# Attention steps of a transformer block on one core: other work goes one item behind each head, and the query and key projections are parted

## The chip, the cores and the metric

One core of a Trainium2 chip runs the whole block as one program. The time is what the device takes for one execution, in microseconds; three runs of the kernel before gave 964.37, 965.12 and 965.25 us, median 965.12 us. One more execution was profiled: it took 964.48 us, of which the profile's span is 962.8 us.

The engines are TensorE (PE; PEld are its weight loads), VectorE (DVE), ScalarE (ACT), GpSimd (POOL) and SyncE (SP), which here only issues DMAs.

## The reference

```python
# x: (32, 256, 128); 16 heads of depth 8; 8 experts, 2 chosen per token, hidden size 512
x = x + attention(layernorm(x))      # q, k, v, softmax(q k' / sqrt(8)) v, concat @ wo + bo
x = x + ffn(layernorm(x))            # router softmax, top 2, relu(x w)^2 w', and one shared expert
```

## The kernel before

The program has two parts. For 32 batch elements ("batches") of 256 tokens it does the attention and the routing; then it runs the experts tile by tile. The change touches the first part alone, some 570 us of the span.

**Steps.** The first part is a software pipeline written out by hand. Step t (from FIRST = -3 to DRAIN - 1 = 33) has 16 slots, one for each head h. In slot h every engine works for several batches at once: TensorE computes the scores of head h of batch t (`scores`, L643, into one of three PSUM banks `ps_s`) and, in the same breath, the transposed scores of head h of batch t-2 (`scoresT`, L666, into one of two banks `ps_st`); VectorE takes the row maxima of batch t (`row_max`, L1050); ScalarE takes the exponentials of batch t-2 (`exp`, L877). Scores of head h wait until the maximum that last used the same bank is taken, `scoresT` until the exponentials two heads before are.

**Other work.** In given slots stand items for the other batches: transposes, the projections, the product with the values (`pv`, L677, in eight parts), the residual, statistics for the two layer norms. In every fourth pair of steps VectorE also has 33 slots with a small operation of the routing (`link`), about one in each slot. Each engine executes its own list in order, so the place in the list decides what waits for what. Before the change ScalarE and VectorE do the items of slot h first and `exp` or `row_max` of the slot last; TensorE does some items ahead of the scores and some behind.

**The way of q and k.** The scores are made exact enough by splitting q and k into three bfloat16 parts. For batch b = t+2, in step t:

- TensorE projects both ahead of the scores of slot 12 (`project_qk`, L624 and L625) into the bank `ps_turn`
- ScalarE writes the first part (`q_hi`, L863) in slot 12
- VectorE subtracts it (`qk_left`, L1045) in slot 13
- ScalarE writes the second part (`qk_mid`, L916) in slot 14
- GpSimd writes the third (`qk_lo`, L563)
- SyncE waits for `qk_lo`, stores all parts to DRAM with six DMAs (L431, L434), waits until they have landed, and loads them back with four DMAs in the stacked layout that the matmuls read (L413, tiles `place` and `k_place`); behind these it loads an x batch (L383) and copies the transposed maxima into the same stack (L422)
- the first scores of batch b, in slot 0 of step b, wait for these four loads (`stacked`), and the first transposed scores of that slot for the maxima's copy (`m_stacked`)

So batch b is projected in step b-2, stored and loaded during step b-1, and used from the start of step b.

GpSimd's list in a step is: scatter rows of an old batch to DRAM (`scatter`, four indirect DMAs), normalise batch t+3, `qk_lo`, normalise the output of batch t-3.

Of the kernel before, what the change touches and what calls it, by code (L numbers as in the profile page):

```python
# [28 lines left out]
def build(nc, x, wq, wk, wv, wo, bo, router_w, w_fc, w_proj, shared_fc, shared_proj, out):  # L29
# [73 lines left out]
    with ExitStack() as ctx:  # L103
# [394 lines left out]
        def _(pool):  # L498
# [107 lines left out]
        def _(pe):  # L606
# [134 lines left out]
            def step(t):  # L741
                on = {d: 0 <= t + d < B for d in (2, 1, 0, -1, -2, -3, -4)}
                for h in range(H):
                    if h == 0 and on[2]:
                        xnT_use(t)
                    if h == 3 and on[1]:
                        project_v(t)
                    if h == 12 and on[2]:
                        project_qk(t)
                    if h == 5 and on[-1]:  # L750
                        maxT(t)
                    if h == 7 and on[-4]:
                        xn2T_use(t)
                    if h == 8 and on[-3]:
                        concT_use(t)
                    if h == 10 and on[-3]:
                        project_o(t)
                    if on[0]:
                        scores_free(t, h)
                    if on[-2]:  # L760
                        scoresT_free(t - 2, h)
                    for q in range(QB):
                        if on[0]:
                            scores(t, h, q)
                        if on[-2]:
                            scoresT(t - 2, h, q)
                    for k in range(QB):
                        if h == 1 + k and on[-3]:
                            pv(t - 3, G - 1, k)
                        if h - k in (5, 9, 13) and on[-2]:  # L770
                            pv(t - 2, (h - k) // 4 - 1, k)
                    if h == 10 and on[-4]:
                        route(t)
                    if h == 10 and t % U == 1 and 0 <= (t - 9) // U < GROUPS:
                        count((t - 9) // U)
                    if h == 4 and on[-3]:
                        oT(t - 3)

            def turn_rows(j):
                wait(pe, rows_loaded[j % V], 16 * (j // V + 1))  # L780
# [71 lines left out]
        def _(act):  # L852
# [94 lines left out]
            def step(t):  # L947
                on = {d: 0 <= t + d < B for d in (2, 1, 0, -1, -2, -3, -4)}
                if t == 1:
                    act.wait_ge(shared_loaded, 32)  # L950
                    act.activation(sfc_parts[:, 0, :], fc_sb[:, :], ACT.Copy).then_inc(sfc_hi_ready, 1)
                for h in range(H):
                    if h == 0 and on[2]:
                        xnT_copy(t)
                    if h == 3 and on[1]:
                        v_copy(t)
                    if h == 3 and on[-3]:
                        o_copy(t - 3, OG - 1)
                    if h == 5 and on[-1]:
                        mT_copy(t)  # L960
                    if h == 11 and t % U == 1 and 0 <= (t - 9) // U < GROUPS:
                        counts_copy((t - 9) // U)
                    if h == 11 and on[-4]:
                        logits_copy(t)
                    if h == 11 and on[-2]:
                        o_copy(t - 2, 0)
                    if h == 7 and on[-4]:
                        xn2T_copy(t)
                    if h == 8 and on[-3]:
                        concT_copy(t)  # L970
                    if h == 12 and on[2]:
# [40 lines left out]
        def _(dve):  # L1012
# [236 lines left out]
                                  ALU.mult).then_inc(y_kept, 1)  # L1249

            def step(t):
                on = {d: 0 <= t + d < B for d in (3, 2, 0, -1, -3)}
                if t == 1:
                    route_constants()
                    dve.wait_ge(sfc_hi_ready, 1)
                    dve.tensor_tensor(sfc_parts[:, 1, :], fc_sb[:, :], sfc_parts[:, 0, :],
                                      ALU.subtract).then_inc(sfc_ready, 1)
                for h in range(H):
                    for g, n in links_at(t, h):
                        link(g, n)  # L1260
                    if h < 4 and on[-1]:
                        split_max(t, h)
                    if h == 5 and on[-3]:
                        reciprocals(t - 3)
                    if h == 6 and on[-3]:
                        normalise(t - 3)
                    if h == 13 and on[2]:
                        qk_left(t)
                    if h == 10 and on[3]:
                        stats_in(t + 3)  # L1270
                    if h == 11 and on[3]:
                        mean_variance(stats1, stats1_done, mv1, mv1_ready, xn1_ready, t + 3)
                    if h == 11 and on[-3]:
                        residual(t - 3)
                    if h == 12 and on[-3]:
                        stats_out(t - 3)
                    if on[0]:
                        row_max(t, h)
                if on[-3]:
                    mean_variance(stats2, stats2_done, mv2, mv2_ready, xn2_ready, t - 3)  # L1280

            for t in range(FIRST, DRAIN):
                step(t)
# [89 lines left out]
```

## Time and profile before

| | us |
|---|---|
| median of three runs | 965.12 |
| profiled execution | 964.48 |
| its span | 962.8 |

| engine | busy us | share of the span |
|---|---|---|
| TensorE | 882.2 | 92% |
| VectorE | 740.9 | 77% |
| ScalarE | 579.8 | 60% |
| GpSimd | 510.1 | 53% |

Busy time of TensorE counts the pipelined ends of matmuls, so a share near 95% can be a full engine. The clock that TensorE was granted is in the column PEclk of a table by stretches: 1.00 is 2.4 GHz, 0.50 is 1.2 GHz. The first scores matmul of step 0 starts at 27.22 us, the last row maximum of step 31 ends at 531.94 us.

### The profile page before, as it was taken

How to read it: one execution, taken by the hardware profiler on the slowest of the kernel's cores; microseconds unless marked ns; L12 is line 12 of the kernel's file. 1: busy time of each engine (PE TensorE's matmuls, PEld its weight loads, DVE VectorE, ACT ScalarE, POOL GpSimd, SP SyncE). 2: the span in 40 equal slices, each digit the busy share in tenths (PEclk: the TensorE clock that was granted, in tenths of full speed). 3: DMA queues.
4: the chain of work that ended last, by engine and by line, in shares of the span. 5: the costliest groups of instructions: out<-in, count | busy, mean ns of one | idle time of the engine just before them, and what ended most of it. 6: DMA issues, size and time to landing. Idle time of an engine off the chain costs nothing.

```text
span 962.8 us, 22324 instructions
## 1 busy us (share of the span) xinstructions
PE 882.2 (92%) x7696; PEld 571.1 (59%) x7696; DVE 740.9 (77%) x1786; ACT 579.8 (60%) x1164; POOL 510.1 (53%) x657
## 2 busy tenths in 40 slices
PE   2789999999898999999989988999999999999995
PEld 1334444444443444444434347799999999999985
DVE  2779989899998898989998437777777777777673
ACT  2157877687776777867777643345555454545541
POOL 5132433466665665656653426505555555555497
PEclk9569999899999999999999769899999999999998
DMA  5646354545454545453542002525555554554286
GB/s 124 140 91 146 98 121 106 125 117 137 120 133 118 136 121 133 116 138 101 147 109 63 26 12 75 172 66 166 156 156 169 146 173 147 166 150 143 65 276 218
DMA packets 108692, 123.28 MB, mean 128 GB/s; under 512 B 13798, under 2 KB 81510, under 8 KB 108582
## 3 DMA queue, kind: packets, MB, share of 16 engines
q1 hardware_dynamic: 99494, 102.70, 40.6%
q0 software_dynamic: 9088, 19.15, 6.4%
q8 instruction: 64, 1.05, 0.5%
q14 instruction: 46, 0.38, 0.1%
HBM read 69.91 MB, written 51.00 MB: 126 GB/s over the span
## 4 chain that ended last, share of the span: by engine, by line
PE 70%; DVE 12%; issue 5%; POOL 5%; ACT 4%; DMA 2%; SPq 1%; POOLq 0%; DVEq 0%
PE ps_o L677 13%; PE ps_s L643 11%; PE ps_s L801 10%; DVE neg_max L1050 6%; PE ps_st L817 6%; PE ps_o L817 5%; PE ps_turn L817 5%; PE ps_st L801 3%; PE ps_turn L689 2%; PE ps_shared L632 2%; POOL row_place L598 2%; PE ps_shared L712 2%; DVE qk_place L1045 2%; PE ps_shared L783 2%; PE ps_o L723 2%
## 5 line engine op out<-in xcount | busy, mean ns | idle before, releaser
L1050 DVE TENSOR_REDUCE neg_max<-ps_s 128x2 f32<-128x512 f32 x512 | 342.1, 684 | 62.6 <-PE ps_s L643 57.3
L877 ACT ACTIVATE prob_place<-ps_st 128x512 f32<-128x512 f32 x512 | 293.4, 600 | 68.7 <-PE ps_st L666 64.8
L643 PE MATMUL ps_s<-k_place,place 48*128 48x256 bf16 x1024 | 192.0, 286 | 36.7 <-DVE neg_max L1050 20.4
L589 POOL DMA_INDIRECT pair_rows<-x_place,mark_row x156 | 149.7, 960 | 140.9 <-DVE mark_row L1237 76.9
L666 PE MATMUL ps_st<-place,k_place 51*128 51x256 bf16 x1024 | 190.6, 283 | 2.4 <-ACT prob_place L877 2.4
L677 PE MATMUL ps_o<-prob_place,v_aug 128*32 128x256 f32 x2048 | 174.0, 414 | 0.7 <-ACT prob_place L877 0.7
L945 ACT ACTIVATE k_place<-prob_place 128x512 f32<-128x512 f32 x148 | 93.2, 631 | 124.4 <-DVE prob_place L1220 116.1
L643 PEld LDWEIGHTS ps_s<-k_place,place 48*128 48x128 bf16 x1024 | 63.9, 96 | 154.0 <-DVE neg_max L1050 96.0
L544 POOL DMA_INDIRECT slot_rows<-row_place,choice_row x128 | 126.0, 984 | 38.6 <-issue 31.8
L1220 DVE TENSOR_SCALAR prob_place<-ps_s 128x512 f32<-128x512 f32 x165 | 113.5, 691 | 10.2 <-PE ps_s L801 5.4
L527 POOL TENSOR_TENSOR rstd<-mv,eps_sb 128x2 f32<-128x2 f32 x64 | 12.7, 198 | 199.3 <-DVE mv L1038 196.1
L801 PE MATMUL ps_s<-xT_parts,fc_parts 128*128 128x512 f32 x351 | 90.2, 401 | 0.0
L945 ACT ACTIVATE prob_place<-prob_place 128x512 f32<-128x512 f32 x72 | 45.4, 631 | 58.5 <-DVE prob_place L1220 54.1
L677 PEld LDWEIGHTS ps_o<-prob_place,v_aug 128*32 128x32 f32 x2048 | 41.5, 111 | 59.1 <-issue 37.0
L666 PEld LDWEIGHTS ps_st<-place,k_place 51*128 51x128 bf16 x1024 | 62.0, 95 | 14.1 <-ACT prob_place L877 9.9
L801 PEld LDWEIGHTS ps_s<-xT_parts,fc_parts 128*128 128x128 f32 x351 | 63.1, 189 | 11.6
L563 POOL TENSOR_TENSOR qk_place<-qk_place 128x512 bf16<-128x512 f32 x32 | 37.0, 1156 | 56.6 <-ACT qk_place L916 56.6
L1210 DVE TENSOR_TENSOR fc_parts<-place,fc_parts 128x512 fp32r<-128x512 f32 x39 | 27.0, 692 | 44.5 <-ACT fc_parts L936 44.5
L817 PE MATMUL ps_o<-place,prob_place 128*128 128x128 f32 x416 | 48.6, 275 | 0.0
L817 PE MATMUL ps_turn<-place,k_place 128*128 128x128 f32 x416 | 48.6, 275 | 0.0
L817 PE MATMUL ps_st<-place,k_place 128*128 128x128 f32 x416 | 48.6, 275 | 0.0
L817 PEld LDWEIGHTS ps_turn<-place,k_place 128*128 128x128 f32 x416 | 47.5, 192 | 0.1
(163 smaller groups left out, 1451.1 us busy)
## 6 DMA issues: line engine op xcount, KB each, us to landing
k_parts<-qk_place SPq DMA_DIRECT2D x96, 128.0 KB
place<-q_parts SPq DMA_DIRECT2D x64, 192.0 KB, 3.8
k_place<-k_parts SPq DMA_DIRECT2D x64, 192.0 KB, 4.3
place<-slot_rows SPq DMA_DIRECT2D x39, 272.0 KB, 3.3
place<-in_w_fc SPq DMA_DIRECT2D x39, 256.0 KB, 3.1
place<-in_w_proj SPq DMA_DIRECT2D x39, 256.0 KB, 2.7
row_place<-pair_rows SPq DMA_DIRECT2D x32, 256.0 KB, 3.4
q_parts<-qk_place SPq DMA_DIRECT2D x32, 192.0 KB
```

Of the source, the lines that this page charges most:

```text
L544: pool.indirect_dma_start(out=slot_rows, out_offset=bass.IndirectOffsetOnAxis(choice_row[:, b // U % 2, r, at:at + 1], 0), in_=rows[:, b % ...
L563: pool.tensor_tensor(qk_parts[:, b % 2, 2, :, :], qk_rest[:, :, :], qk_parts[:, b % 2, 1, :, :], ALU.subtract).then_inc(qk_lo_ready, 1)
L589: pool.indirect_dma_start(out=pair_rows, out_offset=bass.IndirectOffsetOnAxis(mark_row[:, j % V, q:q + 1], 0), in_=y[:, j % V, q, :], in_o ...
L643: done = pe.matmul(ps_s[S_BANK[h]][:, q, :], q_stack[part, b % U, h // 2, q * P:(q + 1) * P], k_stack[part, b % U, h // 2, :], start=True, ...
L666: done = pe.matmul(ps_st[h % 2][:, k, :], k_stack[part, b % U, g // 2, k * P:(k + 1) * P], q_stack[part, b % U, g // 2, :], start=True, st ...
L677: last = pe.matmul(ps_o[32 * j:32 * j + 32, 0:S], v_aug[:, b % U, k, 4 * g + j, second:second + 2, :].rearrange("p a c -> p (a c)"), probs ...
L801: last = pe.matmul(ps_h[f][:, :], weights, xT_parts[:, b % V, a, :], start=n == 0, stop=n == len(PRODUCTS) - 1)
L817: last = pe.matmul(ps_y[b % V][:, q, :], hid[b % V][:, f, q * P:(q + 1) * P], proj_sb[:, f, :] if j is None else proj[:, j % V, f, :], sta ...
L877: act.activation(probs[:, other(h) % 8, :, :], ps_st[h % 2][:, :, :], ACT.Exp, scale=SCALE).then_inc(exp_done, 1)
L945: act.activation(hid[b % V][:, f, :], relu[:, f % 2, :], ACT.Square).then_inc(hid_done, 1)
L1050: dve.tensor_reduce(neg_max[:, b % 2, :, h], ps_s[S_BANK[h]][:, :, :], AX.X, ALU.max, negate=True).then_inc(max_done, 1)
L1220: dve.tensor_scalar(relu[:, f % 2, :], ps_h[f][:, :], 0.0, None, ALU.max).then_inc(relu_done, 1)
```

## The change

Behind `row_max` and `exp` of a slot, and behind the scores, now stand the other items, on all three engines. A table AT gives the slot of each; some items move by one to two slots, and the eight parts of `pv` get slots of their own. The projection of q stands behind the scores of slot 12, that of k behind those of slot 14. `q_hi` follows in slot 14, `qk_left` in slot 0 of the next step, `qk_mid` in slot 1 of it. GpSimd's list becomes: normalise batch t+3, normalise the output of batch t-3, `qk_lo`, scatter.

```diff
+    AT = {"xnT": 0, "v": 3, "oT": 4, "mT": 5, "xn2T": 7, "concT": 9, "route": 10, "count": 10, "wo": 12, "q": 12, "k": 14}
+    PV_AT = [(5, 7), (9, 10), (13, 15), (1, 2)]
@@ gpsimd
             for t in range(FIRST, DRAIN):
+                normalise_in(t + 3)
+                normalise_out(t - 3)
+                qk_lo(t + 2)
                 scatter(t - 10)
-                normalise_in(t + 3)
-                qk_lo(t + 2)
-                normalise_out(t - 3)
@@ tensor
-            def project_qk(t):
+            def project_q(t):
                 b = t + 2
                 wait(pe, shared_free, shared_after(t, "xnT"))
                 wait(pe, conc_ready, b - 4)
+                wait(pe, qk_rest_ready, b)
                 pe.matmul(ps_qk[:, 0, :], wq_sb[:, :], xnT[:, b % 2, :], start=True, stop=True)
+
+            def project_k(t):
+                b = t + 2
                 pe.matmul(ps_qk[:, 1, :], wk_sb[:, :], xnT[:, b % 2, :], start=True, stop=True,
                           skip_group_check=True).then_inc(qk_done, 1)
...
@@ scalar
-                    if h == 12 and on[2]:
-                        q_hi(t)
                     if on[-2]:
                         exp(t - 2, h)
-                    if h == 14 and on[2]:
-                        qk_mid(t)
+                    if h == AT["xnT"] and on[2]:
+                        xnT_copy(t)
+                    if h == 1 and on[1]:
+                        qk_mid(t - 1)
...
+                    if h == AT["k"] and on[2]:
+                        q_hi(t)
@@ vector
                 for h in range(H):
+                    if on[0]:
+                        row_max(t, h)
                     for g, n in links_at(t, h):
                         link(g, n)
-                    if h < 4 and on[-1]:
-                        split_max(t, h)
+                    if h == 0 and on[1]:
+                        qk_left(t - 1)
+                    if 1 <= h < 5 and on[-1]:
+                        split_max(t, h - 1)
...
-                    if h == 13 and on[2]:
-                        qk_left(t)
```

On TensorE, between the route matmuls of slot 10 and the start of the next step, the list before is (`ps_turn` is the bank of q and k, `ps_s`, `ps_st` the scores, `ps_shared` with `wo_sb` the output projection):

```order
L723 MATMUL ps_o<-router_sb,xn2T_all 128x8 x2
L643 MATMUL ps_s2<-k_place,place 128x256
L666 MATMUL ps_st1<-place,k_place 128x256
L643 MATMUL ps_s2<-k_place,place 128x256
L666 MATMUL ps_st1<-place,k_place 128x256
L624 MATMUL ps_turn<-qk_place,wq_sb 128x256
L625 MATMUL ps_turn<-qk_place,wk_sb 128x256
L643 MATMUL ps_s0<-k_place,place 128x256
L666 MATMUL ps_st0<-place,k_place 128x256
```

And now, from slot 12 on:

```order
L651 MATMUL ps_s0<-k_place,place 128x256
L674 MATMUL ps_st0<-place,k_place 128x256
L720 MATMUL ps_shared<-wo_sb,concT 128x128 x2
L629 MATMUL ps_turn<-qk_place,wq_sb 128x256
L651 MATMUL ps_s1<-k_place,place 128x256
L674 MATMUL ps_st1<-place,k_place 128x256
L651 MATMUL ps_s1<-k_place,place 128x256
L674 MATMUL ps_st1<-place,k_place 128x256
L685 MATMUL ps_o<-prob_place,v_aug 32x256 x4
L651 MATMUL ps_s2<-k_place,place 128x256
L674 MATMUL ps_st0<-place,k_place 128x256
```

The k projection (L633) follows only behind the scores that end this piece, two slots behind that of q.

On VectorE the end of a step before: the bank `ps_s1` of slot 15 comes last, and `qk_left` (`qk_place<-ps_turn,qk_place`) stands three maxima ahead of it.

```order
L1031 BN_STATS stats2<-x1_all 128x6 x2
L1050 TENSOR_REDUCE neg_max<-ps_s0 128x2
L1045 TENSOR_TENSOR qk_place<-ps_turn,qk_place 128x512
L1050 TENSOR_REDUCE neg_max<-ps_s1 128x2
L1050 TENSOR_REDUCE neg_max<-ps_s2 128x2
L1050 TENSOR_REDUCE neg_max<-ps_s1 128x2
L1038 BN_AGGR mv2<-stats2 128x2 x2
```

And now; the `ps_s0` below is slot 0 of the next step:

```order
L1042 BN_STATS stats2<-x1_all 128x6 x2
L1061 TENSOR_REDUCE neg_max<-ps_s2 128x2
L1049 BN_AGGR mv2<-stats2 128x2 x2
L1061 TENSOR_REDUCE neg_max<-ps_s1 128x2
L1061 TENSOR_REDUCE neg_max<-ps_s0 128x2
L1056 TENSOR_TENSOR qk_place<-ps_turn,qk_place 128x512
L1061 TENSOR_REDUCE neg_max<-ps_s1 128x2
```

`qk_left` has moved behind the first row maximum of the next step, which reads scores of the next batch.

On GpSimd a step before, from the normalised input on (`qk_place<-qk_place` is `qk_lo`, `slot_rows` the scatter):

```order
L533 TENSOR_TENSOR qk_place<-centred1,rstd1 128x256
L556 TENSOR_TENSOR x_place<-x_place,bo_sb 128x256
L563 TENSOR_TENSOR qk_place<-qk_place 128x512
L527 TENSOR_TENSOR rstd2<-mv2,eps_sb 128x2
L528 TENSOR_TENSOR centred2<-x1_all,mv2 128x256
L531 TENSOR_TENSOR rstd2<-rstd2,minus_half 128x2
L533 TENSOR_TENSOR row_place<-centred2,rstd2 128x2x128
L544 DMA slot_rows<-row_place,choice_row 70144x136 x4
```

And now:

```order
L537 TENSOR_TENSOR qk_place<-centred1,rstd1 128x256
L560 TENSOR_TENSOR x_place<-x_place,bo_sb 128x256
L531 TENSOR_TENSOR rstd2<-mv2,eps_sb 128x2
L532 TENSOR_TENSOR centred2<-x1_all,mv2 128x256
L535 TENSOR_TENSOR rstd2<-rstd2,minus_half 128x2
L537 TENSOR_TENSOR row_place<-centred2,rstd2 128x2x128
L567 TENSOR_TENSOR qk_place<-qk_place 128x512
L548 DMA slot_rows<-row_place,choice_row 70144x136 x4
```

`qk_lo` stands behind the second normalisation, directly ahead of the scatter. SyncE's list is the same as before.

## Rows read from the trace of the kernel before

**Rows 1.** The page, part 1: busy us, share of the span, instructions.

```profile
PE 882.2 (92%) x7696; PEld 571.1 (59%) x7696; DVE 740.9 (77%) x1786; ACT 579.8 (60%) x1164; POOL 510.1 (53%) x657
```

**Rows 2.** Steps 25 to 28: length, busy PE PEld DVE ACT POOL, clock, DMA share.

```profile
419.97:437.82 17.85, 16.40 (x173) 7.55 (x173) 15.64 (x50) 12.33 (x28) 9.89 (x15) 0.90 0.47 113
437.82:453.80 15.98, 14.54 (x157) 6.73 (x158) 14.00 (x36) 12.15 (x27) 9.35 (x15) 1.00 0.50 128
453.80:469.04 15.24, 14.54 (x158) 6.75 (x158) 13.60 (x33) 12.04 (x27) 9.82 (x15) 1.00 0.50 133
469.04:484.75 15.71, 14.54 (x158) 6.74 (x158) 15.01 (x44) 12.13 (x28) 10.29 (x15) 1.00 0.43 121
```

**Rows 3.** Waits from 100 to 540 us: who waited for whom, us, times, longest.

```profile
PEld ps_s L643 <- DVE neg_max L1050: 72.7, 137, 1.9
```

**Rows 4.** SyncE's own waits from 100 to 500 us.

```profile
SPq L431 <- POOL qk_place L563: 171.8, 25, 9.9
SPq L413 <- DMA k_parts<-qk_place: 38.9, 25, 2.9
```

**Rows 5.** Timeline, end of step 27: start, us, instruction, idle before it.

```profile
465.97 0.28 PE L643 MATMUL ps_s<-k_place,place 48*128 48x256 bf16 x1
466.40 0.69 DVE L1050 TENSOR_REDUCE neg_max<-ps_s 128x2 f32<-128x512 f32 x1 [0.30 <-PE ps_s L643]
467.01 0.68 DVE L1045 TENSOR_TENSOR qk_place<-ps_turn,qk_place 128x512 f32<-128x512 f32 x1
467.61 1.88 DVE L1050 TENSOR_REDUCE neg_max<-ps_s 128x2 f32<-128x512 f32 x3
468.25 0.62 ACT L916 ACTIVATE qk_place<-qk_place 128x512 bf16<-128x512 f32 x1
468.95 1.16 POOL L563 TENSOR_TENSOR qk_place<-qk_place 128x512 bf16<-128x512 f32 x1 [1.62 <-ACT qk_place L916]
```

**Rows 6.** SyncE's timeline: steps 27, 24 and 23 from their stores on.

```profile
454.89 1.45 SPq L431 DMA_DIRECT2D q_parts<-qk_place  x3
461.87 0.42 SPq L413 DMA_DIRECT2D k_place<-k_parts  x1
...
405.36 1.46 SPq L431 DMA_DIRECT2D q_parts<-qk_place  x3
411.18 0.42 SPq L413 DMA_DIRECT2D k_place<-k_parts  x1
...
390.12 3.17 SPq L431 DMA_DIRECT2D q_parts<-qk_place  x3
397.90 0.42 SPq L413 DMA_DIRECT2D k_place<-k_parts  x1
```

**Rows 7.** One line's answer (L413, four loads): landing in steps 27, 24, 23.

```profile
DMA to landing us min/median/max: 3.2/4.1/4.7
...
DMA to landing us min/median/max: 3.4/4.2/5.0
...
DMA to landing us min/median/max: 3.2/4.1/5.2
```

**Rows 8.** Steps 0 to 3, columns as in rows 2.

```profile
27.22:39.99 12.77, 10.89 (x42) 4.40 (x42) 10.87 (x21) 2.13 (x4) 3.78 (x6) 0.50 0.53 119
39.99:53.53 13.54, 11.62 (x45) 4.63 (x44) 12.47 (x34) 2.37 (x5) 3.87 (x7) 0.50 0.58 130
53.53:70.25 16.72, 15.68 (x125) 5.80 (x125) 11.77 (x26) 11.10 (x22) 2.90 (x7) 0.63 0.47 105
70.25:84.58 14.33, 13.67 (x152) 6.02 (x152) 13.44 (x31) 11.49 (x25) 3.88 (x7) 1.00 0.52 123
```

**Rows 9.** Stretches around two falls of TensorE's clock, columns as in rows 2.

```profile
287.80:291.20 3.40, 2.33 (x31) 0.77 (x26) 3.40 (x11) 2.89 (x7) 1.72 (x2) 1.00 0.00 0
291.20:294.60 3.40, 3.40 (x25) 0.98 (x26) 3.11 (x12) 1.52 (x3) 3.02 (x5) 0.51 0.53 156
178.60:185.40 6.80, 6.57 (x44) 3.12 (x46) 4.17 (x14) 2.92 (x7) 5.14 (x7) 0.50 0.66 187
```

More of the change, by code:

```diff
@@ L767, in step @@
                     for k in range(QB):
-                        if h == 1 + k and on[-3]:
+                        if h == PV_AT[G - 1][k] and on[-3]:
                             pv(t - 3, G - 1, k)
-                        if h - k in (5, 9, 13) and on[-2]:
-                            pv(t - 2, (h - k) // 4 - 1, k)
-                    if h == 10 and on[-4]:
+                        for n in range(G - 1):
+                            if h == PV_AT[n][k] and on[-2]:
+                                pv(t - 2, n, k)
+                    if h == AT["xnT"] and on[2]:
+                        xnT_use(t)
+                    if h == AT["v"] and on[1]:
+                        project_v(t)
+                    if h == AT["oT"] and on[-3]:
+                        oT(t - 3)
+                    if h == AT["mT"] and on[-1]:
+                        maxT(t)
+                    if h == AT["xn2T"] and on[-4]:
+                        xn2T_use(t)
+                    if h == AT["concT"] and on[-3]:
+                        concT_use(t)
+                    if h == AT["route"] and on[-4]:
                         route(t)
-                    if h == 10 and t % U == 1 and 0 <= (t - 9) // U < GROUPS:
+                    if h == AT["count"] and t % U == 1 and 0 <= (t - 9) // U < GROUPS:
                         count((t - 9) // U)
-                    if h == 4 and on[-3]:
-                        oT(t - 3)
+                    if h == AT["wo"] and on[-3]:
+                        project_o(t)
+                    if h == AT["q"] and on[2]:
+                        project_q(t)
+                    if h == AT["k"] and on[2]:
+                        project_k(t)
             def turn_rows(j):
@@ L952, in step @@
                 for h in range(H):
[L953 to L971, printed above, removed]
-                        q_hi(t)
                     if on[-2]:
                         exp(t - 2, h)
-                    if h == 14 and on[2]:
-                        qk_mid(t)
+                    if h == AT["xnT"] and on[2]:
+                        xnT_copy(t)
+                    if h == 1 and on[1]:
+                        qk_mid(t - 1)
+                    if h == AT["v"] and on[1]:
+                        v_copy(t)
+                    if h == PV_AT[G - 1][1] and on[-3]:
+                        o_copy(t - 3, OG - 1)
+                    if h == AT["mT"] and on[-1]:
+                        mT_copy(t)
+                    if h == AT["xn2T"] and on[-4]:
+                        xn2T_copy(t)
+                    if h == AT["concT"] and on[-3]:
+                        concT_copy(t)
+                    if h == AT["count"] and t % U == 1 and 0 <= (t - 9) // U < GROUPS:
+                        counts_copy((t - 9) // U)
+                    if h == AT["route"] and on[-4]:
+                        logits_copy(t)
+                    if h == max(PV_AT[1][1], AT["count"], AT["route"]) and on[-2]:
+                        o_copy(t - 2, 0)
+                    if h == AT["k"] and on[2]:
+                        q_hi(t)
                     if h == 4 and t % U == 0 and 0 <= t // U - 2 < GROUPS:
@@ L1251, in step @@
             def step(t):
-                on = {d: 0 <= t + d < B for d in (3, 2, 0, -1, -3)}
+                on = {d: 0 <= t + d < B for d in (3, 1, 0, -1, -3)}
                 if t == 1:
@@ L1266, in step @@
                         normalise(t - 3)
-                    if h == 13 and on[2]:
-                        qk_left(t)
+                    if h == 9 and on[3]:
+                        stats_in(t + 3)
                     if h == 10 and on[3]:
-                        stats_in(t + 3)
-                    if h == 11 and on[3]:
                         mean_variance(stats1, stats1_done, mv1, mv1_ready, xn1_ready, t + 3)
-                    if h == 11 and on[-3]:
+                    if h == 12 and on[-3]:
                         residual(t - 3)
-                    if h == 12 and on[-3]:
+                    if h == 13 and on[-3]:
                         stats_out(t - 3)
[L1277 to L1280, printed above, removed]
+                    if h == 14 and on[-3]:
+                        mean_variance(stats2, stats2_done, mv2, mv2_ready, xn2_ready, t - 3)
             for t in range(FIRST, DRAIN):
```

13 lines of the change are left out of this document (removed).

## The prediction, made before the changed kernel was run

> **What bounds the kernel now.** I read the page's engine shares first: TensorE is busy 92% of the span, VectorE 77%, the others at most 60% [rows 1]. A mean over two parts says little, so next come the stretches of single steps, measured from the first scores matmul of a step to that of the next [rows 2]. From step 4 on they repeat in fours: 17.85, 15.98, 15.24 and 15.71 us, together 64.78. The reader is to see two things. In the plain step (15.24) TensorE is busy 14.54 us and VectorE 13.60: TensorE is nearly full and loses 0.7 us. In the step of 15.71 and that of 17.85, where the routing links are done, VectorE is busy 15.01 and 15.64 us. The waits name the loss: TensorE's weight loads for the scores wait 72.7 us for row maxima between 100 and 540 us [rows 3], mostly in slots in which VectorE does an item ahead of the maximum.
>
> The wait table of SyncE's queue then shows what stands beside this. SyncE spends 171.8 us, 6.9 us in each of 25 steps, waiting for `qk_lo`, and 38.9 us waiting for its own stores [rows 4]. So a step of 15 us holds a trip of q and k to DRAM and back that is about 11 to 13 us long and hidden today.
>
> **The changed lists without that trip.** On three engines each slot now begins with the scores, the maximum and the exponential, and the items follow. TensorE's instructions are the same ones; the split of q and k costs one more change between kinds of matmul, under 0.1 us. What goes is the item between a row maximum and the scores that wait for it. Walking a plain step slot by slot (0.60 us for a maximum that follows another, since three take 1.88 with 0.68 for the last [rows 5]; a maximum starts 0.43 us after the first scores matmul, 465.97 to 466.40 [rows 5]) I find no slot in which TensorE must wait: the three score banks cover the two heaviest runs of VectorE. The plain step would be about 14.3 us, a little under TensorE's 14.54 busy us, as that count has pipelined ends in it. The two steps with links stay at VectorE's work: 15.2 and, for the heavier one, some 16.3 us, its 15.64 and about 0.7 for uneven slots. Four steps would take 14.3 + 14.3 + 15.2 + 16.3 = 60.1 us in place of 64.78.
>
> **The trip of q and k.** Here the change adds a wait. Today `qk_lo` of the batch after ends, and its stores start, at 454.89, 1.09 us after step 27 began at 453.80 [rows 2, 6]. In the changed lists `qk_left` stands behind the row maximum of slot 0 of the next step. That maximum reads scores of the next batch, which wait for the loads of that batch. So from the start of a step: 0.43 to the maximum, 0.60 for it, 0.68 `qk_left`, 0.08 to ScalarE, 0.62 `qk_mid`, 0.08 to GpSimd, 1.16 `qk_lo` [rows 5], 0.03 to SyncE: 3.68 us. ScalarE is free by then (`exp` of slot 1 ends about 1.7 us into the step, `qk_left` 1.71), and GpSimd too: `normalise_out`, now ahead of `qk_lo`, is released by VectorE in slot 14 and takes about 2.3 us.
>
> From there the trip is unchanged, six stores and four loads that wait for them. It took, from the start of the first store to the landing of the last load, 461.87 + 4.7 - 454.89 = 11.7 us in step 27, 411.18 + 5.0 - 405.36 = 10.8 in step 24 and 397.90 + 5.2 - 390.12 = 13.0 in step 23 [rows 6, 7]: mean 11.8. Behind the loads SyncE issues the x batch and the copies of the maxima, and slot 0 waits for these too. No row shows when they land; I add 0.4 us and keep 0 and 1.0 as bounds. A step therefore can't be shorter than 3.68 + 11.8 + 0.4 = 15.9 us, with 14.5 and 17.7 as ends of the range for a single step. Today the same sum is 1.09 + 12.2 = 13.3, below every step. The trip runs from the start of one step to the start of the next, so no buffer smooths it: a long trip makes a long step and the following short one gives nothing back. Where the queue is late, TensorE stops in front of slot 0 with everything behind it.
>
> The scatter's four DMAs used to start 2.2 us after `qk_lo` and now start at once. They meet the stores more and the loads less; I count this as nothing, and as plus or minus 0.4 us of the trip in the range.
>
> **The sum, steps 10 to 31** (22 steps, 5.5 groups of four). Plain steps: 15.9 twice. The lighter step with links: 16.1, since one link stands ahead of `qk_left`. The heavier: 16.5, VectorE's work and now and then a long trip. Together 64.4 for 64.78, -0.4 for four, -2 us in all. So nearly the whole 4.7 us that the lists would give back in four steps is taken by the trip.
>
> **Clock.** Between 287.8 and 291.2 us TensorE was busy 2.33 of 3.40 us, and in the stretch behind it the granted clock was 0.51, that is 1.2 GHz, where it had been 2.4; another such fall lasted 6.80 us [rows 9]. In the step with the first one the length was 17.85 us in place of about 16.4 [rows 2]. With 1.6 us of idle time in front of slot 0 (15.9 less 14.3) I expect such falls in about half of the steps. Most of their price lies under the trip; what doesn't is the start of the step, where scores, copy and `qk_left` come some 0.3 us later. 0.3 for half of 22 steps: +3 us.
>
> The Trainium skill says the same of such waits ("TensorE: Matmul & The Clock Gate", section on HAM oscillation): a loop whose matmuls stop for a DMA in each round is slowed again each round. The trace agrees as far as it goes, with 0.51 behind the idle stretch; no row shows it for a DMA wait in a step.
>
> **The start and steps 4 to 9.** Steps 0 and 1 take 12.77 and 13.54 us at a clock of 0.50 [rows 8], less than the trip. The chain there has no scatter beside it, so I take 11.3 for it, between the fastest and the middle row, and 3.9 ahead of it for the slower clock: 15.2 each, +2.4 and +1.7. Step 2 (16.72) is bound by TensorE at the low clock and stays. Step 3, 14.33, becomes 15.7 with the copy of the maxima: +1.4. Steps 4 to 9 are plain or nearly so, 15.4 for 15.2: +1. Together +6.5 us. From step 31 on there is nothing more to load; a step without stalls gives back about 0.5. The part with the experts has the same instructions, and I count 0 for it.
>
> Sum: -2 + 3 + 6.5 - 0.5 = +7 us. The profiled execution took 964.48 us with a span of 962.8, which makes 971.5; it lies 0.6 under the median of 965.12, so I forecast 972 us for the median. Each 0.1 us of the trip is worth about 2 us of the total, for it counts in nearly each step. With the trip at 11.3 or 12.4 the total is 962 or 984: the likeliest case's own range.
>
> **Rivals.**
>
> - The clock falls last longer. If the idle time in front of slot 0 brings the fall of 6.80 us instead of one of 3.4 [rows 9] in every other step, its 2.9 us exceed the slack of 1.6 and leave 1.2 us: 11 times 1.2 is 13 more, 985 us. For it speaks that TensorE stands still in one piece; against it that all but one of the falls between 100 and 540 us were short. Chance 0.15.
> - The trip is hidden after all, and the change is faster. This needs a trip under about 10.6 us, so that 3.68 and it stay under the 14.3 of the lists. The fastest row, 10.8, is close. It could be so if the stores, now 2.6 us later, meet nothing of other queues. Then plain steps take 14.5, the four 60.6, and 5.5 groups give -23; with +3 at the start and -4 in steps 4 to 9 the total is 941 us. Against it: the other two rows are 11.7 and 13.0, and the scatter, now directly behind `qk_lo`, can't leave the stores alone. Chance 0.12.
> - The gains and the trip cancel: the trip is 0.4 us shorter than I take it, because the copy of the maxima is early or the scatter avoids the loads. 8 us fewer: 964.5 us. Chance 0.18.
>
> By the Trainium skill ("DMA: Bandwidth & Descriptors", section on the anatomy of one DMA) a DMA costs about 2.0 us and its bytes at 436 GB/s. With 768 KB each way a trip would be some 7.6 us, and the sum would be that of the second rival, 941 us or less. The trace does not agree: the last load alone landed 4.7 to 5.2 us after its issue and the stores' issue filled 3 to 5 us before [rows 6, 7].
>
> **How the numbers follow.** The forecast, 972 us, has 0.55, the rivals 0.15, 0.12 and 0.18. Under 0.2%, 2 us, a run can't be told from no change. Slower: 0.9 of the forecast, the first rival and 0.15 of the third, 0.67. Faster: the second rival, 0.35 of the third and a little of the first case, 0.20. The same: 0.13. The range of 956 to 988 leaves out the fast rival and the tail of the slow one.
>
> **What would show it.** Right: in the changed profile the first scores of most steps wait for the DMA of `k_place` or of the maxima; `qk_lo` ends 3.6 to 3.9 us after a step's first scores; steps 0 and 1 are over 15 us; TensorE's waits for row maxima fall below a third of the 72.7 us; GpSimd's `qk_lo` waits for nothing but ScalarE; falls of the clock come behind the wait. Wrong: plain steps under 15 us, or no DMA named in front of slot 0, or waits inside the slots as long as before. If the trip comes out at 10.6 us or less, the forecast fails at that term and the time is near 941.

## The result and the profile after

The changed kernel takes 981.9 us (median of four runs, 978.8 to 989.8) where the kernel before took 964.8: the ratio is 1.020, with a 95% interval of 1.017 to 1.023. Timed once more on one chip with others it took 983.6 us, ratio 1.021 (1.016 to 1.026). So it is slower, and by 17 us where 7 had been forecast. The ratios and intervals are those of the runs in the chip's fast state; the quotient of two medians can differ from them by up to 0.6% (here it is 1.018). The profiled execution is the slowest of the four, 989.75 us with a span of 988.0.

Four steps of the changed kernel follow, cut at the same point as [rows 2]: the first scores matmul of steps 24, 25, 26, 27 and 28. Columns: length, then busy us of PE, PEld, DVE, ACT and POOL, granted clock, DMA share, GB/s.

```profile
433.67:450.69 17.02, 14.36 (x161) 6.55 (x158) 15.25 (x45) 12.59 (x28) 11.48 (x17) 1.00 0.48 120
450.69:468.61 17.92, 17.63 (x172) 7.93 (x173) 14.73 (x44) 12.68 (x27) 7.83 (x10) 0.81 0.48 114
468.61:485.29 16.68, 14.46 (x160) 6.57 (x157) 14.92 (x39) 12.42 (x27) 11.70 (x18) 1.00 0.48 122
485.29:502.48 17.19, 14.30 (x156) 6.54 (x157) 13.57 (x32) 12.21 (x26) 10.06 (x15) 1.00 0.50 118
```

The plain step, the last row, takes 17.19 us with TensorE idle for 2.9 of them; in [rows 2] it was 15.24. The heavy step with links, the second row, has TensorE busy almost throughout, at a clock of 0.81. What it stood waiting for is in the table of waits of the changed kernel from 100 to 540 us (who waited for whom, us, times, longest):

```profile
PEld ps_s L651 <- DVE neg_max L1061: 41.4, 90, 0.8
PEld ps_s L651 <- DMA k_place<-k_parts: 36.2, 17, 3.6
PE ps_s L651 <- DMA place<-mT: 30.9, 17, 3.1
```

The first answers to [rows 3]: waits for row maxima went from 72.7 to 41.4 us, so TensorE stops less for VectorE inside the slots. The other two rows are new. They are two views of one wait: the weight load is held for the four loads of q and k, and the matmul behind it for the copy of the maxima, which lands last.

The timeline of slot 0 and of SyncE for that plain step, step 27, shows the trip link by link (... marks a cut; the `k_place` row is the last of the four loads, and the last line is the answer for those four):

```profile
485.29 0.27 PE L651 MATMUL ps_s<-k_place,place 48*128 48x256 bf16 x1 [1.46 <-DMA place<-mT]
485.70 0.69 DVE L1061 TENSOR_REDUCE neg_max<-ps_s 128x2 f32<-128x512 f32 x1 [1.71 <-PE ps_s L651]
486.31 0.68 DVE L1056 TENSOR_TENSOR qk_place<-ps_turn,qk_place 128x512 f32<-128x512 f32 x1
487.03 0.63 ACT L927 ACTIVATE qk_place<-qk_place 128x512 bf16<-128x512 f32 x1
487.73 1.16 POOL L567 TENSOR_TENSOR qk_place<-qk_place 128x512 bf16<-128x512 f32 x1 [2.26 <-ACT qk_place L927]
...
488.92 1.45 SPq L435 DMA_DIRECT2D q_parts<-qk_place  x3
...
496.57 0.42 SPq L417 DMA_DIRECT2D k_place<-k_parts  x1
497.51 1.48 SPq L426 DMA_DIRECT2D place<-mT  x2
...
502.48 0.27 PE L651 MATMUL ps_s<-k_place,place 48*128 48x256 bf16 x1 [2.89 <-DMA place<-mT]
...
DMA to landing us min/median/max: 3.3/4.2/5.1
```

The stores begin 3.63 us after the step (485.29 to 488.92; forecast 3.68). The last load lands at 496.57 + 5.1 = 501.67, 12.75 us later. The first matmul of the next step starts at 502.48, 0.81 us behind that landing, and its row names the copy of the maxima (`place<-mT`). The three add up to the step's 17.19 us.

The same three parts, read from the same rows of every step from 10 to 30 of this execution: the stores begin 4.0 us after the step's start in the mean (3.6 to 3.8 in most steps, 4.64 in those behind a heavy step); the trip takes 12.0 us (11.2 to 13.2), where the kernel before had 11.8 in the same steps; and where TensorE waits, its first matmul comes 0.7 us behind the last landing. That is 16.7 us for the 15.9 of the forecast. So the scatter, which now follows directly behind `qk_lo`, seems to have added 0.2 us to the trip at most.

**Where the 25 us of this execution are.** Of the changed kernel: steps 0 to 3, stretches as in [rows 8], then steps 4 to 9 and steps 10 to 30 in one piece each, then step 31, and the stretch from its end to the first experts.

```profile
26.61:41.16 14.55, 11.38 (x42) 4.05 (x43) 12.29 (x29) 2.51 (x5) 3.86 (x6) 1.00 0.50 117
41.16:56.88 15.72, 11.01 (x45) 4.22 (x45) 11.99 (x25) 2.37 (x5) 3.87 (x6) 1.00 0.50 111
56.88:74.25 17.37, 13.65 (x124) 5.43 (x125) 12.51 (x25) 11.34 (x22) 3.87 (x6) 0.99 0.47 102
74.25:92.12 17.87, 17.75 (x150) 6.87 (x151) 13.13 (x32) 12.11 (x24) 4.28 (x8) 0.73 0.43 99
92.12:192.35 100.23, 93.01 (x956) 41.57 (x953) 84.20 (x217) 74.68 (x159) 35.01 (x59) 0.91 0.46 105
192.35:551.78 359.43, 325.22 (x3355) 145.37 (x3351) 304.98 (x821) 261.41 (x555) 200.81 (x285) 0.92 0.49 117
551.78:567.68 15.90, 15.69 (x154) 6.59 (x158) 12.03 (x28) 11.14 (x23) 3.36 (x5) 0.79 0.06 20
567.68:603.00 35.32, 32.41 (x291) 16.85 (x284) 18.15 (x65) 26.24 (x57) 22.06 (x29) 0.95 0.10 32
```

And of the kernel before, steps 4 to 9, steps 10 to 30 and the same end of the first part:

```profile
84.58:177.54 92.96, 87.63 (x953) 40.83 (x953) 84.87 (x221) 72.63 (x159) 35.66 (x61) 1.00 0.49 113
177.54:517.49 339.95, 314.08 (x3350) 145.09 (x3350) 303.57 (x816) 254.16 (x553) 200.74 (x284) 0.97 0.50 125
517.49:531.94 14.45, 12.79 (x151) 5.43 (x149) 12.62 (x29) 11.35 (x24) 5.98 (x8) 1.00 0.07 22
531.94:571.10 39.16, 36.31 (x265) 14.56 (x266) 11.45 (x54) 23.20 (x49) 17.95 (x24) 0.65 0.07 24
```

- Steps 0 to 3 end at 92.12 in place of 84.58 us: +7.5.
- Steps 4 to 9 take 100.23 us in place of 92.96: +7.3. The clock is 0.91 there, where it had been 1.00.
- Steps 10 to 30, 21 of them, take 359.43 us in place of 339.95, 17.1 each for 16.2: +19.5.
- From the start of step 31 to the end it is 988.0 - 551.8 = 436.2 us in place of 962.8 - 517.5 = 445.3: -9.1. In the kernel before the last two steps, which have no scores, ran at a mean clock of 0.65; here at 0.95.

A second profiled execution of the changed kernel, one of 984.21 us, has +5.3, +7.6, +19.0 and -12.2 for the same four stretches. The gain at the end is there in each of the profiles of experiments 1 to 9 too: 430.6 to 438.3 us from step 31 on, and 445.5 in experiment 10, which has the old lists.

The clock column can't be trusted in the first steps. It has 0.50 for step 1 of the kernel before and 1.00 for step 1 of the changed one, but the scores matmuls of that step take the same time in both. The rows give ns, least, median and greatest: step 1 before, step 1 of the changed kernel, and step 27 of it, at a full clock.

```profile
L643 PE MATMUL ps_s<-k_place,place x32: 389/414/418, 40.0 to 52.6; 48*128 48x256 bf16 x32
...
L651 PE MATMUL ps_s<-k_place,place x33: 367/417/418, 41.2 to 56.9; 48*128 48x256 bf16 x33
...
L651 PE MATMUL ps_s<-k_place,place x32: 266/269/280, 485.3 to 498.8; 48*128 48x256 bf16 x32
```

So TensorE ran at the low clock in step 1 of both, and the record lacks it in one. At the end of the first part the matmuls bear the column out: 405 ns in the median for `scoresT` from 544 to 571 us before, 269 ns from 575 to 599 us now.

### The profile page after: what moved, and what is told of

Same layout as the page of the kernel before. It is cut to its first block, busy times and chain, and to the rows that moved or that the text cites. A ratio compares the mean times of both kernels' runs of the same rounds, so it can differ in the third digit from the quotient of the medians.

```text
span 988.0 us, 22328 instructions
## 1 busy us (share of the span) xinstructions
PE 894.0 (90%) x7696; PEld 570.7 (58%) x7696; DVE 743.4 (75%) x1786; ACT 588.4 (60%) x1164; POOL 510.0 (52%) x657
## 4 chain that ended last, share of the span: by engine, by line
PE 50%; DVE 13%; DMA 11%; POOL 9%; issue 9%; SPq 6%; ACT 1%; POOLq 0%; DVEq 0%; ACTq 0%
PE ps_s L812 10%; PE ps_o L685 7%; DVE neg_max L1061 6%; PE ps_s L651 6%; DMA place<-mT 6%; PE ps_st L828 5%; PE ps_o L828 5%; PE ps_turn L828 5%; PE ps_st L812 3%; DMA k_parts<-qk_place 3%; POOL row_place L602 2%; SPq L417 2%; SPq L435 2%; PE ps_shared L794 2%; PE ps_st L674 2%
## 5 line engine op out<-in xcount | busy, mean ns | idle before, releaser
L651 PE MATMUL ps_s<-k_place,place 48*128 48x256 bf16 x1024 | 199.7, 298 | 59.8 <-DMA place<-mT 36.9
L674 PE MATMUL ps_st<-place,k_place 51*128 51x256 bf16 x1024 | 194.9, 291 | 0.3 <-ACT prob_place L888 0.2
L685 PE MATMUL ps_o<-prob_place,v_aug 128*32 128x256 f32 x2048 | 176.6, 419 | 0.4 <-ACT prob_place L888 0.4
L651 PEld LDWEIGHTS ps_s<-k_place,place 48*128 48x128 bf16 x1024 | 65.5, 97 | 184.0 <-DMA k_place<-k_parts 61.4
L685 PEld LDWEIGHTS ps_o<-prob_place,v_aug 128*32 128x32 f32 x2048 | 41.6, 111 | 60.5 <-issue 36.9
L812 PE MATMUL ps_s<-xT_parts,sfc_parts 128*128 128x512 f32 x144 | 42.0, 441 | 6.7 <-DVE xT_parts L1217 6.6
```

The costliest lines, as they stand in the source:

```text
L651: done = pe.matmul(ps_s[S_BANK[h]][:, q, :], q_stack[part, b % U, h // 2, q * P:(q + 1) * P], k_stack[part, b % U, h // 2, :], start=True, ...
L674: done = pe.matmul(ps_st[h % 2][:, k, :], k_stack[part, b % U, g // 2, k * P:(k + 1) * P], q_stack[part, b % U, g // 2, :], start=True, st ...
L685: last = pe.matmul(ps_o[32 * j:32 * j + 32, 0:S], v_aug[:, b % U, k, 4 * g + j, second:second + 2, :].rearrange("p a c -> p (a c)"), probs ...
L812: last = pe.matmul(ps_h[f][:, :], weights, xT_parts[:, b % V, a, :], start=n == 0, stop=n == len(PRODUCTS) - 1)
```

## The experiments

Each is timed beside the kernel before on the same chip, whose median was 963.1 to 964.1 us there (single runs 953.7 to 966.7). Lines and differences are against the changed kernel where nothing else is said.

**1. The new lists, the old way of q and k.**

```diff
-    AT = {... "q": 12, "k": 14}
+    AT = {... "q": 12, "k": 12}
@@ scalar:  q_hi(t) in slot 12, qk_mid(t) in slot 14
@@ vector:  qk_left(t) in slot 13 of the same step
@@ gpsimd:  scatter, normalise_in, qk_lo, normalise_out
```

> The lists of the changed kernel, but the way of q and k as before: both projected behind the scores of slot 12, q_hi in slot 12, qk_left in slot 13, qk_mid in slot 14 of the same step, and GpSimd's list as before. Theory A (the trip of q and k to DRAM and back bounds the steps of the changed kernel): the trip is hidden again, no DMA stands in front of slot 0, plain steps take 14.3 to 14.6 us, and the whole about 940 us, faster than both. Rival B (the new order of the other items and the falls of the clock cost the time): still 975 to 985 us.

Measured: 952.0 us (941.5 to 956.5), ratio 0.989 (0.985 to 0.994). The waits for the DMAs are all but gone (`PEld ps_s L651 <- DMA k_place<-k_parts` has 2.2 us in place of 36.2), and the time is 30 us under the changed kernel. The order of the other items is a gain of 12 us; the late split of q and k turns it into a loss. The median is 12 us above the 940 expected; the profiled execution is the fastest of the four, 941.5 us, and even that has falls of the clock. Its step 13, at a full clock, and its steps 25, 26 and 27:

```profile
217.89:234.38 16.49, 14.58 (x173) 6.99 (x174) 15.92 (x49) 12.15 (x27) 9.93 (x14) 1.00 0.47 123
...
409.49:428.00 18.51, 16.04 (x176) 7.41 (x173) 16.82 (x51) 12.70 (x28) 9.85 (x14) 0.91 0.44 110
428.00:444.70 16.70, 15.60 (x161) 6.76 (x158) 13.98 (x38) 12.72 (x27) 9.82 (x14) 0.90 0.49 122
444.70:459.41 14.71, 14.17 (x160) 6.62 (x158) 13.36 (x33) 12.35 (x27) 9.81 (x14) 1.00 0.56 138
```

The plain step takes 14.71 us, not 14.3. The heavy one takes 16.49 us at a full clock and 18.51 at 0.91.

**2. The old lists, the new way of q and k.** The kernel before with `qk_left(t - 1)` behind `row_max(t, 0)`, `qk_mid(t - 1)` in slot 1, and GpSimd's list of the changed kernel; both projections stay ahead of slot 12.

> The lists of the kernel before, with one part of the change: qk_left behind the first row maximum of the next step, qk_mid in slot 1 of it, GpSimd's list as in the changed kernel. Theory A: steps are bound by 3.7 + 11.8 us and the copy of the maxima, some 17 us, and the total is 975 to 990 us, like the changed kernel. Rival B: 965 us as before, as the lists are the old ones.

Measured: 977.7 us (975.0 to 978.2), ratio 1.014 (1.010 to 1.017). The late split, with the GpSimd list that belongs to it, is enough for 14 us of loss. TensorE waits for the copy of the maxima 16 times from 100 to 540 us (`PE ps_s L644 <- DMA place<-mT: 26.0, 16, 2.9`), at the same mean clock as before, 0.98 from 85 to 540 us. With experiment 1 this closes the case against the rival: the loss goes with the late split, in either set of lists, and not with the order of the other items. Both experiments move GpSimd's list together with the split, so no run parts these two; that the trip itself grew by 0.2 us only speaks for the split.

**3. The copy of the maxima ahead of the loads.**

```diff
             def step(t):
+                b = t - 1
+                ... copy of the maxima (m_stacked)
                 b = t + 1
                 ... wait for the stores, four loads
                 ... load_x(t + 4)
-                b = t - 1
-                ... copy of the maxima (m_stacked)
```

> The changed kernel, but SyncE issues the copy of the transposed maxima ahead of the four loads of q and k, while the stores land. Theory C (the copy lands 0.9 us after the loads and adds that to each bound step, which the prediction put at 0.4): 0.9 us less in about 20 steps, 962 to 966 us, and the wait in front of slot 0 is for k_place alone. Rival (the copy lies under the loads' landing): 980 us as the changed kernel.

Measured: 964.4 us (959.7 to 967.4, ten runs), ratio 1.001 (0.999 to 1.004). Two small DMAs issued some 5 us earlier give back 17.5 us, all that the change had lost. Its waits from 100 to 540 us:

```profile
PEld ps_s L651 <- DMA k_place<-k_parts: 34.3, 25, 2.6
PE ps_s L651 <- DMA k_place<-k_parts: 22.7, 20, 2.1
```

The copy is no longer named; the steps are still bound by the trip, now by its loads. Not all of the 17.5 us is the copy's own time: TensorE's waits are shorter, and the mean clock from 85 to 540 us rose from 0.92 to 0.95.

**4. TensorE kept busy in front of slot 0.**

```diff
+                    if h == 0 and t >= 2 and on[0]:
+                        wait(pe, max_done, H * t + 1 - S_AGO[0])
+                        for _ in range(20):
+                            pe.matmul(ps_s[0][:, 0, 0:P], ident_bf[:, :], ident_bf[:, :], start=True, stop=True,
+                                      skip_group_check=True)
                     if on[0]:
                         scores_free(t, h)
```

> The changed kernel with 20 matmuls of 128x128 in bfloat16 that nobody reads ahead of the scores of slot 0, some 1.1 us of TensorE's time in each step from 2 on, so that it isn't idle while it waits for the trip. Theory D (falls of the clock behind the wait cost about 10 us, as they lengthen the steps with links, which the trip does not bound): fewer falls, 970 to 975 us. Rival (the falls lie under the trip): 980 to 984 us, and where the trip doesn't bind the matmuls cost their 1.1 us.

Measured: 970.9 us (965.8 to 978.0), ratio 1.009 (1.005 to 1.013): 11 us less, with more work for TensorE. The stretch from 85 to 540 us of the changed kernel, and then of this one:

```profile
85.00:540.00 455.00, 417.27 (x4285) 186.19 (x4284) 388.22 (x1038) 334.79 (x709) 233.12 (x343) 0.92 0.48 114
```

```profile
85.00:540.00 455.00, 432.43 (x4904) 212.52 (x4900) 395.09 (x1045) 335.27 (x718) 237.52 (x347) 0.98 0.49 117
```

The mean clock went from 0.92 to 0.98, which is also that of the kernel before in the same stretch:

```profile
85.00:540.00 455.00, 422.01 (x4518) 194.63 (x4518) 404.20 (x1080) 344.50 (x748) 247.96 (x360) 0.98 0.48 118
```

If the clock is either 1.00 or 0.50, a mean of 0.92 is 16% of the stretch, 73 us, at 1.2 GHz. One of these falls, around the start of the heavy step 25 of the changed kernel: first the wait in the timeline (2.66 us for the copy of the maxima) and then two stretches:

```profile
450.69 0.27 PE L651 MATMUL ps_s<-k_place,place 48*128 48x256 bf16 x1 [2.66 <-DMA place<-mT]
...
449.20:452.60 3.40, 1.92 (x23) 0.74 (x23) 1.50 (x4) 1.40 (x4) 1.33 (x3) 1.00 0.03 7
452.60:459.40 6.80, 6.80 (x48) 3.00 (x46) 4.65 (x15) 4.01 (x8) 5.05 (x5) 0.50 0.45 131
```

**5. The split one maximum earlier.** `qk_left(t)` behind `row_max(t, 15)`, `qk_mid(t - 1)` in slot 0; k still behind slot 14.

> The changed kernel with qk_left one maximum earlier: behind the row maximum of slot 15 and so ahead of that of the next batch's slot 0, and qk_mid in slot 0 of the next step. k is still projected behind slot 14. Theory A (a step can't be shorter than the time from its start to qk_lo, plus the trip): qk_lo ends 2.7 us after the step's start in place of 3.7 to 4.6, so 1.0 us less in some 18 bound steps, 962 to 966 us. Rival (the trip binds by something else than its start, as by the DMA queues' load): 980 us.

Measured: 971.1 us (968.9 to 983.0), ratio 1.013 (1.005 to 1.021). 11 us less, where 16 to 20 were expected: the way is right, the size a miss. In its step 27, which begins at 467.23, `qk_lo` starts at 469.15 and ends 3.1 us after the step's start, not 2.7, so only part of the microsecond was won:

```profile
467.23 0.28 PE L651 MATMUL ps_s<-k_place,place 48*128 48x256 bf16 x1
467.37 0.68 DVE L1056 TENSOR_TENSOR qk_place<-ps_turn,qk_place 128x512 f32<-128x512 f32 x1
469.15 1.20 POOL L567 TENSOR_TENSOR qk_place<-qk_place 128x512 bf16<-128x512 f32 x1 [0.22 <-ACT qk_place L927]
```

**6. Experiments 3 and 4 together.**

> The changed kernel with both of the former remedies: the copy of the maxima ahead of the loads, and 20 unread matmuls ahead of slot 0 from step 2 on. If the copy (17.5 us) and the falls of the clock (11 us) are two causes, they add up: 953 to 957 us. If they are one, as a shorter wait also lets the clock stand, 962 to 965 us.

Measured: 953.5 us (951.4 to 957.4), ratio 0.990 (0.985 to 0.995). 28.5 us under the changed kernel, the sum of 17.5 and 11, as expected of two causes. They aren't wholly apart, since experiment 3 alone had already raised the clock.

**7. Experiment 1 and matmuls where its heavy step stands.** 24 unread matmuls ahead of slot 0, only for t >= 8 with t % 4 == 1.

> The first experiment (lists of the changed kernel, q and k split as before; 952 us), with 24 unread matmuls ahead of slot 0 of the heavier steps with links alone, where its trace has TensorE idle for 1.8 us. Theory D (falls of the clock lengthen these steps from 16.2 to 17.6 to 20.3 us, 14 us in all): no or few falls there, 936 to 942 us. Rival: no falls avoided, 952 us or a little more.

Measured: 933.2 us (928.5 to 935.4), ratio 0.970 (0.966 to 0.975). It is the fastest version of the study, 31 us under the kernel before on its chip and 49 under the changed one. Steps 24 to 27 of it:

```profile
388.05:404.21 16.16, 15.61 (x184) 7.95 (x180) 15.80 (x44) 13.35 (x29) 10.65 (x15) 1.00 0.52 127
404.21:419.81 15.60, 14.58 (x174) 6.99 (x174) 15.04 (x48) 11.71 (x26) 9.11 (x14) 1.00 0.51 130
419.81:435.08 15.27, 14.17 (x160) 6.61 (x157) 14.01 (x38) 12.64 (x27) 9.83 (x14) 1.00 0.55 134
435.08:449.79 14.71, 14.17 (x160) 6.62 (x156) 13.37 (x33) 12.36 (x27) 9.82 (x14) 1.00 0.56 138
```

61.7 us for four steps, the matmuls among them, where the prediction had 60.1 for lists with neither the trip nor a fall. The second row is the heavy step, at a full clock. Its 24 matmuls stand ahead of the cut and lengthen the row before it, so the two rows belong together: 31.76 us, where steps 24 and 25 of experiment 1 took 14.71 + 18.51 = 33.22. Step 26 is 15.27 for 16.70.

**8. Other slots for the split.** q and k behind slot 11, `q_hi` in slot 12, `qk_left` in slot 14, `qk_mid` in slot 15, GpSimd's old list, the copy of the maxima first.

> The lists of the changed kernel, both projections behind slot 11, q_hi in slot 12, qk_left in slot 14 (where VectorE has the least beside its maximum), qk_mid in slot 15, GpSimd's list as before, and the copy of the maxima ahead of the loads. Theory A: the trip starts 1.6 us into a step and ends by 13.5 us, under all steps; VectorE's pile at slots 12 and 13 of the first experiment goes; plain steps 14.3 us in place of 14.7, falls rarer, 935 to 945 us. Rival (the place of qk_left has no part in the steps' length): 952 us as the first experiment.

Measured: 940.8 us (938.2 to 944.8), ratio 0.977 (0.972 to 0.983): in the range expected, 11 us under experiment 1. The plain step of its profile, 445.50 to 460.24, is 14.74 us all the same and not 14.3, so that reason was wrong. What it has less of is falls of the clock: all its heavy steps run at 1.00, the six from 9 to 29 in 16.0 to 16.8 us, and the falls that remain lie in the step behind, as in step 26 with 0.82 and 18.61 us. Its first scores wait for the loads again, 20 times for 11.7 us in all.

**9. Experiment 8 with the 24 matmuls of 7.**

> The balanced placing (940.8 us) with the 24 unread matmuls ahead of slot 0 of the heavier steps with links. If the balanced placing and the matmuls remedy two things, 925 to 932 us, below the 933.2 of the early split with them. If the balance only avoided the same falls of the clock, 933 to 940 us.

Measured: 944.9 us (942.7 to 947.2), ratio 0.981 (0.976 to 0.986). Both expectations fail: the matmuls help nothing here. Steps 13 and 14 of its profile:

```profile
223.68:239.05 15.37, 14.85 (x176) 6.99 (x174) 14.15 (x45) 12.03 (x27) 9.81 (x14) 1.00 0.56 133
239.05:257.64 18.59, 17.39 (x161) 7.51 (x158) 14.65 (x37) 12.53 (x27) 9.87 (x14) 0.82 0.45 109
```

The matmuls stand ahead of the heavy steps, which had a full clock in experiment 8 without them. The falls come one step later, here as there, and nothing stands in front of those. In experiment 1 it was mostly the heavy steps that had them. Why the falls lie elsewhere in experiment 8 is open.

**10. The kernel before with the same matmuls.**

> The kernel before with the same 24 matmuls. Its trace has falls of the clock near the start of four of these steps, some 1.5 us each, and 2.9 for the long one. Theory D: 5 to 8 us fewer, 956 to 959 us. Rival (its idle time lies elsewhere, as the items stand ahead of the scores): 964 to 966 us.

Measured: 965.3 us (957.7 to 969.6), ratio 1.002 (0.998 to 1.006). No gain. Steps 24 and 25 of the kernel before, and then of this one:

```profile
404.27:419.97 15.70, 14.54 (x158) 6.73 (x158) 14.99 (x44) 12.13 (x28) 10.29 (x15) 1.00 0.53 130
419.97:437.82 17.85, 16.40 (x173) 7.55 (x173) 15.64 (x50) 12.33 (x28) 9.89 (x15) 0.90 0.47 113
...
405.02:422.08 17.06, 15.88 (x182) 8.14 (x182) 16.07 (x49) 12.78 (x29) 11.29 (x17) 1.00 0.51 120
422.08:438.01 15.93, 14.83 (x174) 7.24 (x172) 14.63 (x44) 11.69 (x26) 8.94 (x13) 1.00 0.50 127
```

The fall in the heavy step is gone, 17.85 to 15.93 us, but the matmuls themselves lengthen the row before from 15.70 to 17.06: 32.99 for 33.55. Steps 17 and 21 come out alike. And the step behind, 26, which had a full clock and 15.98 us before, now has 0.82 and 18.53 in this execution, the slowest of the ten. So the reason that the expectation gave for the rival, idle time elsewhere, holds in part only.

**The changed kernel again**, in the last group:

> The changed kernel once more, beside the others on one chip: 978 to 990 us as in its first runs; the spread of 11 us between runs comes with how much of the span the clock is low, so each run's time goes with its mean clock.

Measured: 983.6 us (979.8 to 984.9). The spread between its runs does not follow the mean clock over the whole span: the run of 984.87 had 0.936 and that of 984.21 had 0.954. That part of the expectation fails; but as the record lacks the low clock of the first steps in some executions, means over the whole span can't be compared anyhow.

## Why the prediction was right and where it was wrong

- **What bounds the steps: right.** The forecast named the trip of q and k, its start behind the first maximum, and the place of the wait; the trace shows all three, and experiments 1 and 2 show it from both sides. The second rival, that the trip stays hidden, fell: TensorE's row named the copy, the trip's last link, in 17 of some 26 steps between 100 and 540 us. The third, with a trip 0.4 us shorter, fell too: it was 0.2 us longer.
- **The start of the trip, 3.68 us: right for the plain step, too short in the mean.** The plain step has 3.63. Behind the heavy step VectorE is late: step 26 of the changed kernel begins at 468.61, and its stores 4.65 us later, as SyncE's timeline has it:

```profile
473.26 1.45 SPq L435 DMA_DIRECT2D q_parts<-qk_place  x3
```

  The mean over steps 10 to 30 is 4.0 us, and the sum had no term for the late start.
- **The trip, 11.8 us: near.** 12.0 in the mean, inside the bounds of 10.8 to 13.0 except for one step of 13.2.
- **The copy of the maxima, 0.4 us: too small.** It is 0.81 in the step shown and 0.7 in the mean. The prediction had bounds of 0 and 1.0 for it and chose the value without a row near it. Start, trip and copy together make 16.7 us for 15.9, 0.8 more. Of the 21 steps from 10 to 30 it counts in some 15, all but the heavy ones and step 23 (next point): some 12 us, an estimate from these means.
- **The clock, +3 us: too small, and for a wrong reason.** "Most of their price lies under the trip" holds for plain steps with a short fall and not for the heavy ones, which VectorE and TensorE bound. There the fall comes behind the wait of the step before and costs its full price: 17.8 to 19.3 us in steps 13, 17, 21 and 25 for 16.5 in the forecast, 7 us in all. Step 23, a plain one, took 18.57 us at a clock of 0.72, 2.7 us more than the forecast's. Keeping TensorE busy gave 11 us back. The first rival had this cause and nearly this time, 985 us, but put the price into every other step.
- **Steps 4 to 9, +1 us: wrong.** They were taken as "plain or nearly so", 15.4 for 15.2, below the forecast's own 15.9 for a step that the trip bounds, and with no fall of the clock. They cost 7.3 us, and 7.6 in the second profile.
- **The lists alone, 60.1 us for four steps: a little too good.** Steps 12 to 15 of experiment 1, all at a full clock, take 61.7: 15.3 and 16.5 for the two with links, as forecast (15.2 and 16.3), but 15.3 and 14.7 for the two others, for 14.3 each. The 60.6 us of the second rival are 60.5 by its own terms, which changes nothing. And the step with the fall at 291 us, whose length the forecast compares with "about 16.4" by [rows 2], isn't among those rows.
- **Steps 0 to 3, +5.5 us: near.** 7.5 and 5.3 in the two profiles. Steps 0 and 1 came out at 14.55 and 15.72 us (forecast 15.2 each), with the slow matmuls that the forecast assumed. Step 3 took 17.87 us at a clock of 0.73, for 15.7.
- **The end, -0.5 us: wrong by size.** It gave back 9.1, with a higher clock in the last two steps, which no term foresaw. Without it the sum would have missed by 9 us more: that the total came out as near as it did is luck.
- **Waits for row maxima** fell to 41.4 us, not below a third of 72.7. TensorE now waits for the DMA and less for VectorE, but the waits inside the slots are not gone.

So the steps that failed are terms of the sum: in steps 10 to 30, forecast at +1 us with the clock, the late start behind heavy steps, the copy and the falls of the clock made it +19.5; steps 4 to 9, forecast at +1, cost 7.3; and the end of the first part hid 9 us of it.

The Trainium skill describes the falls behind a wait ("TensorE: Matmul & The Clock Gate", section on HAM oscillation: matmuls that stop for a DMA in each round are slowed each round). The trace agrees in part: the mean clock was 0.92 where the kernel before had 0.98, but not every round was slowed, as step 27 ran at 1.00 behind a wait of 1.46 us. The price of a DMA that the prediction takes from the Trainium skill ("DMA: Bandwidth & Descriptors", section on the anatomy of one DMA) is stated there for DMAs that GpSimd issues; those of the trip are issued by SyncE, and the trip measured 10.8 to 13.2 us in the two traces where the estimate by that price was 7.6.

## What to carry to other kernels

Before an operation is moved over the start of a step, follow what it feeds to the point where it is needed, through every queue, and compare the sum with the shortest step and not with the mean: here 13.3 us were free under 15.2, and 2.6 us more made TensorE wait for the DMAs in about two of three steps. Ask then which DMA lands last behind the one that you look at, for a small one issued behind large ones ends the wait. A wait in one piece in front of TensorE costs more than its length if the clock falls behind it, and here that cost most in the steps that the wait itself does not bound. Before matmuls are put in to avoid a fall, read from the trace in which step it lies.

## What was not expected of the hardware

- Behind 2.66 us of an idle TensorE came a stretch of 6.8 us at 1.2 GHz (experiment 4's rows); over 455 us of steps the mean clock was 0.92. 20 matmuls that nobody reads, in front of the wait, brought it to 0.98, and with the copy moved as well to 1.00:

```profile
85.00:540.00 455.00, 440.12 (x5076) 216.91 (x5075) 406.23 (x1079) 346.63 (x747) 243.72 (x355) 1.00 0.49 118
```

  (experiment 6, the same stretch).
- The same 24 matmuls brought 19 us in experiment 7 (952.0 to 933.2), nothing in the kernel before (963.1 and 965.3) and nothing in experiment 9 (940.8 and 944.9). In experiment 1 most falls lay in the steps ahead of which the matmuls were put; in experiments 8 and 9 they lay one step later, and in experiment 10 the matmuls cost about what the falls had.
- The clock record can lack a low stretch: it has 1.00 for step 1 of the changed kernel, whose scores matmuls take 417 ns as at 1.2 GHz, and not 269. The time of a like matmul is the check.
